# Row sums of a sparse attention on GpSimd and VectorE, and its front normalised token tile by token tile

## The diff under test

L0's MLP keeps its last block's `up` and `down` for the next program block (`Rest`), where they run without a boundary before L1's own work. The last two blocks' `down` products are reordered by token tile. VectorE finishes each token tile of x and takes its variance. GpSimd takes the inverse root with a power. ScalarE normalises the row. TensorE transposes one token tile at a time, ScalarE scales and shifts it in four small pieces, and VectorE splits it. Latent keys are made in two halves of 256 tokens, between all four first query products. In the main loop the exponential no longer accumulates its row sum: GpSimd adds halves and then quarters of four tiles' probabilities, and VectorE reduces the remaining 50 elements of each row ahead of the reciprocal. GpSimd's rotations of head groups 2 and 3 are placed between those sums. Six modulation products of L0's MLP also move to earlier blocks.

```diff
+class TileNorm:
...
+    def vector_variance(self, v, t):
+        v.bn_stats(R.st6[:, t, :], R.X[:, t, :])
+        v.drain()
+        v.bn_aggr(R.mv[:, t, :], R.st6[:, t, :]).then_inc(self.var_done, 1)
+    def pool_root(self, pool, t):
...
+        pool.tensor_scalar_add(x, R.mv[:, at, 1], self.eps)
+        pool.tensor_scalar_mul(neg, R.mv[:, at, 0], -1.0)
+        pool.drain()
+        pool.tensor_tensor(root, x, R.expo[:], ALU.pow)
+        pool.drain()
+        pool.tensor_tensor(bias, neg, root, ALU.mult).then_inc(self.root_done, 1)
+    def scalar_row(self, act, t):
+        act.wait_ge(self.root_done, t + 1)
+        act.activation(self.xn[:, t, :], R.X[:, t, :], ACT.Identity, bias=R.rs4[:, 2, t:t + 1],
+                       scale=R.rs4[:, 1, t:t + 1]).then_inc(self.xn_done, 1)
+    def tensor_turn(self, pe, t):
...
+        for k in range(NK):
+            mm = pe.transpose(self.banks[t % len(self.banks)][:, k * P:(k + 1) * P], self.xn[:, t, k * P:(k + 1) * P],
+                              self.R.ident[:])
+    def scalar_values(self, act, t):
+        act.wait_ge(self.turn_done, t + 1)
+        for k in range(NK):
+            op = act.activation(self.hf[:, t, k, :], bank[:, k * P:(k + 1) * P], ACT.Identity, ...)
+    def vector_split(self, v, t):
+        v.wait_ge(self.f_done, t + 1)
+        v.tensor_copy(R.hTh[:, :, part], self.hf[:, t]).then_inc(self.hi_done, 1)
+        v.drain()
+        v.tensor_tensor(R.hTl[:, :, part], self.hf[:, t], f32(R.hTh[:, :, part]), ALU.subtract).then_inc(self.lo_done, 1)
...
-            START = [("ck", 0, 0), ("proj", 0, 0), ("proj", 0, 1), ("kv", 0, 0), ("kv", 0, 1), ("proj", 0, 2),
-                     ("q", 0, 0), ("q", 0, 1), ("k", 0, 0), ("proj", 0, 3)]
+            START = [("proj", 0, 0), ("proj", 0, 1), ("ck", 0, 0), ("proj", 0, 2), ("ck", 0, 1), ("proj", 0, 3),
+                     ("kv", 0, 0), ("kv", 0, 1), ("q", 0, 0), ("q", 0, 1), ("k", 0, 0)]
...
+                def latent(t, ps):
+                    part = slice(2 * t * P, 2 * (t + 1) * P)
+                    pe.wait_ge(norm.lo_done, 2 * (t + 1))
...
+                def first_queries(t, ps):
+                    pe.wait_ge(norm.hi_done, t + 1)
+                    for i, (h, w) in enumerate(((hTh, wh), (hTh, wl), (hTl, wh))):
+                        if i == 2:
+                            pe.wait_ge(norm.lo_done, t + 1)
...
+                        if job == ("proj", 0, 0):
+                            norm.tensor_turn(pe, 2)
+                        if job == ("ck", 0, 0):
+                            norm.tensor_turn(pe, 3)
...
                 def exps(n):
+                    if is1:
+                        act.activation(p, p, ACT.Exp, bias=nmin[:, n % NP:n % NP + 1], scale=-1.0).then_inc(exp_done, 1)
+                        return
...
+                        if is1 and n % 4 == 0:
+                            v.wait_ge(half_done, (n - NP) // 4 + 1)
...
                 def inverse_sums(hg, t, n):
-                    v.wait_ge(exp_done, first + 4 * n)
+                    if is1:
+                        v.wait_ge(quarter_done, hg * NQ + t + n)
+                        v.tensor_reduce(ssum[:, first:first + 4 * n], quarter[:, 4 * t:4 * (t + n), :], AX.X,
+                                        ALU.add).then_inc(ssum_done, 1)
+                        v.drain()
+                    else:
+                        v.wait_ge(exp_done, first + 4 * n)
...
+                    rest.vector(v, norm)
+                    for t in range(1, NT):
+                        norm.vector_split(v, t)
...
+                def row_sums(u):
+                    first = 4 * u % NP
+                    pool.wait_ge(exp_done, 4 * u + 4)
+                    pool.tensor_tensor(half[:], prob[:, first:first + 4, 0:W // 2], prob[:, first:first + 4, W // 2:W],
+                                       ALU.add).then_inc(half_done, 1)
+                    pool.drain()
+                    if u >= NQ and u % NQ == 0:
+                        pool.wait_ge(ssum_done, u // NQ)
+                    pool.tensor_tensor(quarter[:, 4 * (u % NQ):4 * (u % NQ) + 4, :], half[:, :, 0:W // 4], half[:, :, W // 4:W // 2],
+                                       ALU.add).then_inc(quarter_done, 1)
+                    pool.drain()
...
+                for u in range(U if is1 else 0):
+                    row_sums(u)
+                    if u in (1, 5):
+                        pool.wait_ge(raw_done, COUNT["proj", 1, NQ - 1])
+                        rope_half(pool, *l1_tiles(2 + u // 4), 0)
+                        rope_half(pool, *l1_tiles(2 + u // 4), 1)
+                    if u in (2, 6):
+                        rope_cosines(pool, *l1_tiles(2 + u // 4))
+                        rope_add(pool, *l1_tiles(2 + u // 4)).then_inc(rope_done, 1)
...
+        def rest_tensor(pe, after):
+            up(pe, LASTB)
+            for s, t in ((6, 0), (6, 1), (7, 0), (6, 2), (7, 1), (6, 3), (7, 2)):
+                down(pe, s, t)
+            pe.wait_ge(act_done, MT * NBLK)
+            after.tensor_turn(pe, 0)
+            down(pe, LASTB, 3)
+            after.tensor_turn(pe, 1)
...
+        def rest_vector(v, after):
...
+            v.drain()
+            hidden_lo(v, LASTB * MT + MT - 1).then_inc(hl_done, 1)
+            v.wait_ge(xg_done, 1)
+            for t in range(tiles):
+                x = R.X[:, t, :]
+                v.wait_ge(y_last, t + 1)
+                v.tensor_tensor(scaled[:, t, :], psY[t][:], G[:], ALU.mult)
+                v.drain()
+                v.tensor_tensor(x, x, scaled[:, t, :], ALU.add)
+                v.drain()
+                after.vector_variance(v, t)
+            after.vector_split(v, 0)
...
-                for _ in () if swiglu else range(10):
-                    pe.matmul(psG[0][:], R.identr[:], hTh[:, 0, :], start=True, stop=True)
```

More of the change, by code:

```diff
@@ L89, in clear_past, with follow @@
     def clear_past(self, sp):
[L91 to L98, removed]
+        for scope in self.past:
+            for first, after in scope.runs():
+                sp.sem_clear(range(first, after))
+    def follow(self, scope, cleared=True):
+        if cleared:
+            for past in self.past:
+                past.sem_ctx.close()
+            self.past = []
+        if scope:
+            self.past.append(scope)
     def close(self):
@@ L621, in attention @@
             S.below_top((60 if is1 else 20) * KB)
-        w_in = [S.sem("w_in0"), S.sem("w_in1")]
+        w_in = [S.sem(f"w_in{i}") for i in range(2 if is0 else 0)]
         w_hi, w_lo, small_in, pre_in, pre_hi = (S.sem(n) for n in ("w_hi", "w_lo", "small_in", "pre_in", "pre_hi"))
@@ L815, in with_banks @@
                     continue
-                if is1 and job == ("proj", 0, 1):
-                    out.append((job, 2))
+                if is1 and job in START[0:6]:
+                    out.append((job, 0 if job[0] == "ck" else job[2] + 1))
+                    last = 0
                     continue
@@ L897, in _ @@
             def _(sp):
-                R.clear_past(sp)
+                if not is1:
+                    R.clear_past(sp)
                 def modulation_weights():
@@ L1311, in run @@
                         act.activation(rows[:], psA[i][:], ACT.Copy).then_inc(mod_rows, 1)
-                    elif kind == "ck":
-                        act.wait_ge(ck_mm, 1)
+                    elif kind == "ck" and x == 1:
+                        act.wait_ge(ck_mm, 2)
                         act.activation(ckh[:], psA[i][:], ACT.Copy).then_inc(ckh_done, 1)
+                        act.wait_ge(ckh_done, 1)
+                        for dst, src in far_parts(farh, ckh):
+                            op = act.activation(dst, src, ACT.Copy)
+                        op.then_inc(far_done, 1)
                     elif kind == "rT":
@@ L1320, in run @@
                         raw_copy(hg, x, bank(i))
[L1321 to L1325, removed]
+                        if is1 and (hg, x) == (0, 0):
+                            norm.scalar_row(act, 3)
+                            norm.scalar_values(act, 3)
                     elif kind == "kv" and is1:
@@ L1397, in _ @@
                 if is1:
-                    norm.scalar_row(act)
-                    norm.scalar_values(act)
+                    rest.scalar(act)
+                    act.activation(early[:], R.zero[:], ACT.Exp)
+                    for t in range(3):
+                        norm.scalar_row(act, t)
+                        norm.scalar_values(act, t)
                 if is2:
@@ L1807, in _ @@
                 elif is1:
+                    rest.gpsimd(pool)
+                    for t in range(NT):
+                        norm.pool_root(pool, t)
                     pool.wait_ge(ckl_done, 1)
@@ L1878, in _ @@
                         pool.tensor_tensor(x, x, xn[:, t % 2, :], ALU.add).then_inc(x_done, 1)
-        R.follow(S)
+        R.follow(S, not is1)
```

(131 more changed lines are left out.)

205 lines of the change are left out of this document (88 added, 117 removed).

## What the kernel has to compute

```python
# end of L0
x = x + attn(_ln(x) * (scale1 + 1.0) + shift1) * gamma1
h = _gelu_tanh((_ln(x) * (scale2 + 1.0) + shift2) @ Wfc1.T + bfc1)
x = x + (h @ Wfc2.T + bfc2) * gamma2
# L1, 16 heads of 32, 4 key and value heads, latent width 128
...
proj = t_emb @ W_ada.T + b_ada
scale, shift = (proj[:, :C], proj[:, C:])
mu = jnp.mean(x, axis=-1, keepdims=True)
...
```

## Baseline

| | |
|---|---|
| time, two runs | 542.67 and 551.84 us, median 547.26 |
| profiled execution | 543.67 us, span of the slowest core 541.9 us |
| spans of the eight cores | 532.8 to 541.9 us |
| busy over the span | PE 91%, PEld 75%, DVE 68%, ACT 56%, POOL 26% |
| L0's last `down` product ends | about 275.3 us |
| L1's main loop, roughly | 297 to 352 us |
| exponentials of L1 | 64 of 476 ns, and 64 accumulator reads of 213 ns |

### Profiler output for the unedited kernel

How to read it: one execution, slowest core, us unless ns; L and a number is a source line. 1 busy time by engine, 2 the same in 40 slices (tenths; PEclk the granted TensorE clock), 3 DMA queues, 4 the chain that set the end, 5 groups by cost and what they waited for, 6 DMA issues and landing times. The chain is left out here.

```text
span 541.9 us, 10339 instructions; the slowest of 8 cores (532.8 to 541.9 us)
## 1 busy us (share of the span) xinstructions
PE 491.7 (91%) x3619; PEld 406.4 (75%) x3619; DVE 368.3 (68%) x1101; ACT 302.0 (56%) x716; POOL 139.5 (26%) x142
## 2 busy tenths in 40 slices
PE   7797998989898899999999999999778999999896
PEld 6587787766675688888867877778567789999675
DVE  2676757488866754696377789876779566776564
ACT  1353987769973533433124779975567263644441
POOL 0000486267200032643221370000142011121050
PEclk9898999999999999999999989999969999999999
DMA  5666000421500655234022000000600086450001
GB/s 196 222 154 194 2 1 1 148 108 31 206 1 2 226 213 232 79 155 157 0 104 112 2 1 2 3 0 2 233 0 2 1 345 234 144 212 1 21 1 39
DMA packets 9603, 51.28 MB, mean 95 GB/s; under 512 B 2256, under 2 KB 3152, under 8 KB 5456
## 3 DMA queue, kind: packets, MB, share of 16 engines
q1 hardware_dynamic: 9264, 50.60, 26.1%
q10 hardware_dynamic: 288, 0.02, 0.0%
HBM read 50.09 MB, written 0.52 MB: 93 GB/s over the span
## 5 line engine op out<-in xcount | busy, mean ns | idle before, releaser
L1359 ACT ACTIVATE l0a_prob<-l0a_prob,l0a_nmin 128x512 f32<-128x512 f32 x64 | 46.0, 720 | 9.7 <-DVE l0a_nmin L1563 9.5
L1563 DVE CUSTOM_DVE_ANT_0 l0a_prob<-l0a_psS,l0a_mask 128x512 f32<-128x512 f32 x64 | 42.6, 685 | 1.6 <-issue 1.6
L1142 PE MATMUL l0a_psT<-res_ident,l0a_prob 128*128 128x128 f32 x256 | 39.5, 276 | 0.9 <-ACT l0a_PT L1368 0.9
L2200 POOL TENSOR_TENSOR l0m_hidl<-l0m_hid,l0m_hidh 128x512 fp32r<-128x512 f32 x16 | 22.1, 1394 | 67.9 <-DVE l0m_hidh L2165 67.9
L1142 PEld LDWEIGHTS l0a_psT<-res_ident,l0a_prob 128*128 128x128 f32 x256 | 30.3, 141 | 8.9 <-ACT l0a_PT L1368 2.9
L1368 ACT ACTIVATE l0a_PT<-l0a_psT 128x512 f32<-128x512 f32 x48 | 28.3, 590 | 11.5 <-PE l0a_psT L1142 11.3
L2028 PE MATMUL l2m_psG<-res_hTh,res_l2m_wh 128*128 128x256 f32 x124 | 34.6, 279 | 0.0
L2028 PE MATMUL l2m_psG<-res_hTh,res_l2m_wl 128*128 128x256 f32 x124 | 34.5, 278 | 0.0
L2028 PE MATMUL l2m_psG<-res_hTl,res_l2m_wh 128*128 128x256 f32 x124 | 34.5, 278 | 0.0
L2120 DVE TENSOR_TENSOR res_l0m_wl<-res_l0m_stage,res_l0m_wh 128x1024 fp32r<-128x1024 f32 x14 | 18.8, 1342 | 23.0 <-ACT res_l0m_wh L2080 23.0
L2080 ACT ACTIVATE res_l0m_wh<-res_l0m_stage 128x1024 fp32r<-128x1024 f32 x14 | 14.7, 1058 | 32.6 <-PE l0m_psY L2039 28.4
(11 more groups left out here) (503 smaller groups left out, 1563.1 us busy)
## 6 DMA issues: line engine op xcount, KB each, us to landing
res_l2m_stage<-in_l2m_w SPq DMA_DIRECT2D x8, 1536.0 KB, 6.7
res_l0m_stage<-in_l0m_w SPq DMA_DIRECT2D x8, 1024.0 KB, 7.1
res_l_wmod<-in_wmod SPq DMA_DIRECT2D x6, 1024.0 KB, 4.9
res_l_raw<-in_l_w SPq DMA_DIRECT2D x1, 3072.0 KB, 16.1
res_l_raw<-in_l1a_w SPq DMA_DIRECT2D x1, 2432.0 KB, 14.3
res_l_raw<-in_l2a_w SPq DMA_DIRECT2D x1, 2304.0 KB, 10.2
cond_w<-in_wmod SPq DMA_DIRECT2D x2, 1024.0 KB, 13.7
l0a_wmod<-in_wmod SPq DMA_DIRECT2D x2, 1024.0 KB, 12.2
```

Of the source, the lines that this page charges most:

```text
L1142: mm = pe.transpose(psT[m % 2][:, c * P:(c + 1) * P], prob[:, m % NP, k0:k0 + P], R.ident[:])
L1359: act.activation(p, p, ACT.Exp, bias=nmin[:, n % NP:n % NP + 1], scale=-1.0, accum_out=ssum[:, n:n + 1]).then_inc(exp_done, 1)
L1563: v.tensor_tensor_reduce(prob[:, n % NP, 0:W], psS[n % NS][:, 0:W], other, -L.scale, BIG, ALU.add, ALU.min, nmin[:, n % NP:n % NP + 1]).th ...
L2200: pool.tensor_tensor(hidl[:, s % 2, m, :], hid[:, m, :], f32(hidh[:, s % 2, m, :]), ALU.subtract).then_inc(hl_done, 1)
```

## Expected

TensorE was taken to bound the kernel nearly everywhere, except in the hand-over and the loop, where ScalarE was busy 27.7 of 28 us. The sum: 543 - 4.5 (hand-over) + 1 (loop) = 539.5 us, range 533.5 to 546.5.

## On the chip

The edit cost 3.7% of the run time.

The changed kernel takes 562.21 us (median of 11 runs, 559.45 to 569.75) against 541.94 us before (10 runs). The ratio is 1.0374, with a 95% interval of 1.0343 to 1.0404: 20 us slower, where 539.5 us, 2.4 us faster, was forecast.

The account below looks back on a forecast made before the run.

Parts of the forecast that it names:

- the reads: Loop: ScalarE's accumulator reads, 0.10 us each, 6.4 us over 64 tiles; removing them would show perhaps 4 us.
- the loop's net loss of 1 us: Second attention's loop: 5 us given back at group sums against about 4 us gained, ending about 1 us worse.
- three stops: Loop: VectorE waits for GpSimd's sums and reduces, 3 to 4 us each, 1 to 2 hidden; 5 us lost.
- the way to the other side: Loop: rotations delay every group's sums and VectorE slows beside GpSimd; loop loses 6 us and more, time 545 us.
- The hand-over: From last MLP product to second attention: tile-by-tile work starts head transposes at 15 us against 19.3; gains about 4.5 us.
- the delay by the rotations: Loop: GpSimd's rotations delay the sums in every group; with VectorE slowed, the loop loses 6 us and more.

## Looking back

### Why the prediction was wrong

The main cause first: the row sums of the second attention, made by GpSimd and VectorE. With them alone put on the kernel before, its loop over 64 tiles went from 61.6 to 77.5 us, and the one execution in which every core had a mean granted clock of 0.97 or more took 555.5 us against 540.2; with ScalarE's sums back in the changed kernel the loop went from 77.4 to 62.9 us and the time from 562 to 546.5 us (two of four executions; the others took 552.7 and 557.7). Three runs that added the parts one by one split the loop's 15.8 us:

| kernel | loop, us: median, all cores | granted clock over it | step |
|---|---|---|---|
| before | 61.6, 61.4 to 62.9 | 0.95 to 1.00 | |
| new front, ScalarE's sums | 62.9, 62.0 to 64.3 | 0.90 to 0.94 | +1.3, cause open |
| and GpSimd's two adds, unused | 67.7, 66.4 to 71.2 | 0.84 to 0.97 | +4.8, GpSimd beside VectorE; on the cores with a high clock +3.6 |
| and VectorE's reductions, of other data, no wait | 70.9, 69.8 to 71.4 | 0.89 to 0.95 | +3.2, 4.0 us of reductions |
| the changed kernel | 77.4, 76.4 to 78.6 | 0.83 to 0.91 | +6.5, VectorE waiting for the quarter sums, less what the reads give |

That the sums cost 14.5 to 15.9 us together is measured both ways. The single steps are less sharp, by a microsecond or so, as the cores of one run differ and the granted clock differs with them.

The step that failed is the loop's net loss of 1 us (5 us for three stops partly hidden, less 4 us for the reads, and nothing for GpSimd beside VectorE); it measured 15.8.

Point by point, each step of the prediction in short and what came of it:

- The accumulator reads taken off ScalarE were to show about 4 of their 6.4 us. No such gain is seen. The step from 70.9 to 77.4 us takes the reads away and adds the wait for the quarter sums, 6.5 to 7.4 us a core (median 7.4), and it costs 6.5 us: if the wait counts for its length, the reads gave 0.9 us at most. A larger gain, eaten by a wait that costs more than its length, is not excluded, as no run took the reads away alone. What the traces show is why ScalarE's freed time was of little use: it was busy 27.7 of 28 us before, and in the changed kernel it stood 17.0 us waiting for VectorE's minima in one loop (slowest core). A busy share of 24.7 of 28 looked like slack on VectorE; there it came in small pieces, the longest wait of that stretch being 0.6 us.
- VectorE was to stop three times for a group's sums, 3 to 4 us each with the reduction, waiting tiles were to hide 1 to 2 us of each, and 5 us in all to come back (the middles of these ranges give 6). The stop was right in kind and near in size: VectorE waited 3.3, 1.8 and 1.4 us on the slowest core and then reduced for 0.99 us each time. GpSimd's rotations were about 0.7 us of the first wait; its adds were the larger part. What failed is the hiding. The wait, with the reads' gain already taken off, cost 6.5 us and the reductions 3.2 for 4.0, together 9.7 where the sum had a net loss of 1. TensorE made scores two tiles ahead and then waited 4.0 us for a minimum in the first stop, so ScalarE ran dry 1.4 us into it.
- GpSimd slowing VectorE stood only in the way to the other side, and at nothing in the sum. It costs 4.8 us (3.6 on the cores with a high granted clock): with GpSimd's adds beside it and no wait for their sums, VectorE's busy time in the loop rose by about 8 us, its casts of 128x128 taking 400 and 377 ns instead of 238 and 219. The Trainium skill, "SBUF — State Buffer", section "Who interferes with whom", says that GpSimd shares one pair of ports with VectorE and that a cast or an operation with two SBUF inputs can contend for it. By that rule the traces agree for the casts, whose mean grew by 160 ns; the twelve subtractions of 128x128 with two inputs in SBUF grew much less, from 395 to 413 ns. That mechanism and the delay by the rotations were named, as a loss of 6 us and more in the loop and 545 us in all; the loop lost 15.8 and the time was 562.
- The hand-over was to gain 4.5 us. It gained 0.8, from 24.1 to 23.3 us, and the MLP ahead of it lost 2.6. On the slowest core the first query product did come 3.4 us behind the last product, where 3 was put. The second half of the latent keys ended at 16 us instead of 12.5 and the head transposes began at 19.3 instead of 15. Three things were left out. GpSimd's root for the last tile took 2.9 us, as two operations on one element took 1.0 us each beside VectorE's split. ScalarE, in order, took the last tile's row at 285.5 us though its root was ready at 282.6. And TensorE fell to the 1.2 GHz level behind gaps of 0.9 and 1.85 us; before the change ten filler matmuls stood behind the last product, and the granted clock was 1.00 throughout. With the gaps filled again the hand-over took 22.0 us, 1.3 less. That the order of the engines' queues is the rest is read from the timeline and was not tested.
- The end of the MLP was taken as unchanged. On core 0, whose MLP part took 92.2 us, TensorE waits 0.9 us for VectorE's split of weights and 0.6 us at the new block boundary, and turns the first tile ahead of the last product, 0.4 us. Ahead of that split VectorE makes four modulation products one block earlier instead of two, GpSimd's additions to x start 1.2 us later (219.3 instead of 218.1 us), and two products instead of one take 1.8 us beside them instead of 0.7. That the first brings the others about is argued. In the run with ScalarE's sums back the boundary took 2 us on one core, TensorE's granted clock was 0.52 behind it, and the MLP's part took 95.6 us there.
- The low clock in the loop (granted 0.50 from 324 to 330 us, after a stop) is a small part in the changed kernel: with 28 filler products in each stop the granted clock over the loop was 0.92 to 0.96 instead of 0.83 to 0.91, and the loop took 76.5 us instead of 77.4. It is not nothing elsewhere: in the run with ScalarE's sums and GpSimd's adds made but not used, the loop took 66.4 us on a core at 0.97 and 71.2 on one at 0.84. Whether the clock makes the loop long there, or what makes it long lowers the clock, stays open.

The sum was 543 - 4.5 + 1 for hand-over and loop. Measured by stage, the MLP's part changed by +2.6, the hand-over by -0.8 and the loop by +15.8.

### What to carry to other kernels

Before taking work off the engine that looks full, ask which engine's instruction starts each round. A wait put on that engine in program order can cost its whole length: here the step that added 6.5 to 7.4 us of waiting and freed 6.4 us on ScalarE lost 6.5 us. A sum that moves to GpSimd would better be read several tiles later than it is made, not at the point where the old sum was ready; no run here tried that. The price of GpSimd running beside VectorE's SBUF casts belongs in the sum from the start.

### What the runs showed of the hardware that was not expected

GpSimd's operations on one element per row took 1.01 and 1.03 us beside VectorE's split, against 0.22 and 0.57 us for the first tiles: so the delay goes both ways (VectorE's casts of 128x128 grew by 160 ns beside GpSimd's adds). Lifting TensorE's granted clock over the loop (0.83 to 0.91 on the eight cores) to 0.92 to 0.96 by fillers gave 0.9 us only, while between two cores of the run with ScalarE's sums and GpSimd's unused adds a clock of 0.97 went with a loop of 66.4 us and one of 0.84 with 71.2.
